# A selective-scan layer with routed experts: the chain ahead of the first scan cut into halves of 256 tokens, convolutions moved between the scans, and a new order in the tail

## What was changed

Ahead of the first scan, the step size, u, its transposes, rounding and stacking of chunk 0 are done for 256 tokens, then for the other 256; the first unit needs 128 tokens only and waits for the first 128-token copy. The convolutions of the second group, all but two of the first chunk's taps, and the sixth projection are issued between the first scans. VectorE's order at the start is new: small constants ahead of the patch sums, the second group's norm behind the first convolution. The skip term c * D is no longer a product with a diagonal on TensorE; VectorE adds it to the sum in PSUM. In the tail, the last norm stands ahead of the first gated product, ScalarE does two instead of five weight conversions ahead of the first silu, some rests of weights pass from GpSimd to VectorE, and the token weights stand ahead of the slot arithmetic, the last step of which now gives the signal to the scatter.

```diff
 # TensorE ahead of the scans
-            for n in range(IC):
-                project(n)
-            transposes(1)
-            pe.wait_ge(xnT_ok, 2 * G)
-            for n in range(IC, 2 * IC):
-                project(n)
...
-            for i in range(IC):
-                coefficients(0, i)
+            for n in range(IC):
+                project(n)
+            transposes(1)
...
+            coefficients(0, 0)
+            pe.wait_ge(xnT_ok, 2 * G)
+            project(3)
+            coefficients(0, 1)
+            project_first(4)
+            coefficients(0, 2)
+            project_second(4)
             time_step_product(0, 0)
             b_transposes(0)
             time_step_product(0, 1)
             b_copies(0)
-            u_transposes(0)
-            u_copies(0, 0)
+            first_transposes(0)
+            first_copies()
+            inputs(0)
+            first_transposes(1)
 # the new pieces on VectorE (ScalarE's first_linear, first_softplus and first_high are cut likewise)
+            def first_step(half):
...
+                tokens = slice(HALF * half, HALF * (half + 1))
+                dve.scalar_tensor_tensor(dt[0][:, 0, tokens], dt[0][:, 0, tokens], 0.0, u[:, 0, tokens],
+                                         ALU.max, ALU.add).then_inc(dt_ok if half else half_dt, 1)
+            def first_inputs(half):
...
+                dve.tensor_tensor(u[:, 0, tokens], dt[0][:, 0, tokens], hid[0][:, 0, tokens],
+                                  ALU.mult).then_inc(u_ok if half else half_u, 1)
+            def first_stacked(a):
+                dve.wait_ge(first_mm, a + 1)
+                dve.tensor_copy(stacked[:, 0, :, a, :], ps[:, 5 + a, :].rearrange("p (j c) -> p j c", j=BLOCKS)
+                                ).then_inc(first_ok, 1)
 # VectorE between the first scans
-            time_step(0, 0)
-            first_taps(1, 2)
-            third_tap(1, 2)
-            u_low_part(0)
-            time_step(0, 1)
-            fourth_tap(1, 2)
-            first_stacked(0)
+            b_split(0)
+            first_taps(1, 0)
+            first_step(0)
+            first_inputs(0)
+            dve.wait_ge(b_mm, 1)
+            dve.tensor_copy(b_copied[:, :, :, :], copied_b(0)).then_inc(b_copied_ok, 1)
+            diagonal(0, BUILT_BY_DVE[0])
+            first_low(0)
+            first_step(1)
+            first_inputs(1)
+            first_stacked(0)
+            first_stacked(1)
             diagonal(0, BUILT_BY_DVE[1])
             for n in range(UNITS):
                 scanned(n)
                 if n == 0:
-                    first_stacked(1)
+                    first_low(1)
+                    last_taps(1, 0)
+                if n == 1:
+                    rest_stacked()
                     diagonal(0, BUILT_BY_DVE[2])
-                if n == 1:
+                    first_taps(1, 1)
+                if n == 2:
+                    time_step(0, 1)
+                    diagonal(0, BUILT_BY_DVE[3])
+                if n == 3:
+                    last_taps(1, 1)
+                if n == 4:
                     u_low_part(1)
-                if n == 2:
-                    diagonal(0, BUILT_BY_DVE[3])
+                    first_taps(1, 2)
                 if n == 5:
+                    last_taps(1, 2)
...
+                if n == 6:
                     time_step(0, 2)
 # the skip term
+            def with_skip(z):
...
+                dve.scalar_tensor_tensor(ps[:, YBANK, :], hid[g][:, i, :], par[:, i, P_D:P_D + 1], ps[:, YBANK, :],
+                                         ALU.mult, ALU.add).then_inc(skip_ok, 1)
-                pe.matmul(ps[:, YBANK, :], diagD[:, i // 2, i % 2, :], hid[g][:, i, :], start=True, stop=True)
 # the tail on ScalarE
-            for v in range(4, 9):
+            for v in range(4, 6):
                 high_part(act, v)
             silu(0, 0)
...
-            high_part(act, 9)
+            for v in range(6, 8):
+                high_part(act, v)
...
             silu(1, 1)
+            high_part(act, 8)
+            high_part(act, 9)
 # the tail on VectorE
             second_rows()
+            normed(G + 1)
             gated(0, 0)
             x_low(2, 0)
-            normed(G + 1)
...
             one_hots()
+            token_weights()
             tile_counts()
             slots()
-            token_weights()
```

More of the change, by code:

```diff
@@ L262, in program @@
         stacked_ok = sem("stacked_ok")
+        half_ln = sem("half_ln")
+        half_dt = sem("half_dt")
+        half_end = sem("half_end")
+        half_u = sem("half_u")
+        half_uT = sem("half_uT")
+        half_high = sem("half_high")
+        half_low = sem("half_low")
+        first_mm = sem("first_mm")
+        first_ok = sem("first_ok")
         dt_mm = sem("dt_mm")
@@ L374, in low_at @@
         def low_at(s):
-            first = BY_POOL + 2 + 2 * (s - FIRST_STEP)
+            first = BY_POOL + 1 + 2 * (s - FIRST_STEP)
             return range(first, min(first + 2, len(HALVES)))
@@ L639, in diagonal_of @@
                     ALU.mult).then_inc(diag_pool, 1)
-            pool.wait_ge(dt_ok, 2)
-            diagonal_of(BUILT_BY_POOL[0])
-            inputs_of(pool, 0, 1)
+            pool.wait_ge(u_ok, 1)
+            for s in BUILT_BY_POOL[:2]:
+                diagonal_of(s)
             for n in range(UNITS):
                 weighted(pool, n)
-                if n < 3:
-                    diagonal_of(BUILT_BY_POOL[1 + n])
+                if n < 2:
+                    diagonal_of(BUILT_BY_POOL[2 + n])
+                if n == 2:
+                    inputs_of(pool, 0, 1)
                 if n == 6:
@@ L660, in _ @@
             pool.wait_ge(xn_ok, TPG * (G + 2))
-            for v in range(BY_POOL - 1, BY_POOL + 2):
-                low_part(pool, v)
-            pool.wait_ge(low_ok, BY_POOL + 2)
+            low_part(pool, BY_POOL - 1)
+            pool.wait_ge(low_ok, BY_POOL)
             pool.wait_ge(pos_ok, 1)
@@ L757, in dt_softplus, with first_linear, first_softplus, first_high @@
                     act.activation(u[:, i, :], u[:, i, :], ACT.Ln, bias=1.0).then_inc(lnp_ok, 1)
-            def first_step(i):
-                dt_linear(0, i)
-                dt_softplus(0, slice(i, i + 1))
+            def first_linear(half):
+                act.wait_ge(dt_mm, 1)
+                tokens = slice(HALF * half, HALF * (half + 1))
+                x = ps[:, step_bank(0, 0), tokens]
+                act.activation(dt[0][:, 0, tokens], x, ACT.Identity, bias=par[:, 0, P_DTB:P_DTB + 1])
+                chain(act.activation(u[:, 0, tokens], x, ACT.Abs, bias=par[:, 0, P_DTB:P_DTB + 1]))
+            def first_softplus(half):
+                part = u[:, 0, HALF * half:HALF * (half + 1)]
+                chain(act.activation(part, part, ACT.Exp, scale=-1.0))
+                act.activation(part, part, ACT.Ln, bias=1.0).then_inc(lnp_ok if half else half_ln, 1)
+            def first_high(half):
+                if half:
+                    act.wait_ge(uT_mm, 1)
+                else:
+                    act.wait_ge(half_uT, 1)
+                act.activation(u_high[:, 0, HALF * half:HALF * (half + 1)], first_u(half),
+                               ACT.Copy).then_inc(u_high_ok if half else half_high, 1)
             def u_high_part(z):
@@ L815, in _ @@
             act.activation(negA[:, :, :], par[:, :, P_A:P_A + N], ACT.Exp).then_inc(expA_ok, 1)
-            act.wait_ge(pads_ok, 1)
+            act.wait_ge(pads_ok, G)
             transposed_to_sbuf(act, 0)
-            for n in range(0, IC):
-                projected(n)
+            projected(0)
+            projected(1)
+            conv_silu(0)
+            projected(2)
             transposed_to_sbuf(act, 1)
-            for i in range(IC):
-                conv_silu(i)
-                projected(IC + i)
+            conv_silu(1)
+            projected(3)
+            conv_silu(2)
             act.preload_act_table_set("natural_log_exp_and_others")
-            first_step(0)
-            first_step(1)
+            projected(4)
+            first_linear(0)
+            first_softplus(0)
+            first_linear(1)
+            act.sem_inc(dt_lin, 1)
+            first_softplus(1)
             act.wait_ge(negA_ok, 1)
             act.wait_ge(starts_ok, 1)
-            act.wait_ge(end_ok, 1)
-            u_high_part(0)
+            act.wait_ge(half_end, 1)
+            first_high(0)
             for n in range(NH):
@@ L833, in _ @@
             last.then_inc(decay_ok, 1)
+            dt_linear(0, 1)
+            first_high(1)
+            act.wait_ge(end_ok, 1)
             for n in range(NH):
@@ L836, in _ @@
             last.then_inc(decay_ok, 1)
+            dt_softplus(0, slice(1, 2))
+            decays_of(1, lambda: dt_linear(0, 2))
+            projected(5)
             u_high_part(1)
-            decays_of(1, lambda: dt_linear(0, 2))
             u_stacked(1, 0)
@@ L976, in normed @@
```

(131 more changed lines are left out.)

102 lines of the change are left out of this document (61 added, 41 removed).

## The computation

```python
h = patches @ proj_w.T + proj_b + pos_emb
x = layernorm(h)
hidden, gate = split(x @ in_proj_w.T)                       # 384 channels each
c = silu(causal_conv4(hidden) + conv_b)                     # along the 64 tokens of an image
ts, Bm, Cm = split(c @ x_proj_w.T, [48, 64])
dt = softplus(ts @ dt_proj_w.T + dt_b); dt[last] *= alpha
state_t = exp(-exp(A_log) * dt_t) * state_(t-1) + dt_t * Bm_t * c_t     # 16 states per channel
y = ((state * Cm).sum(states) + c * D) * silu(gate); y[last] *= feature_gating
h = h + y @ out_proj_w.T
x = layernorm(h); logits = x @ gate_w.T                     # 8 experts, the best two, weights normalized
h = h + sum over the two experts of w_e * ffn_e(x) + ffn_shared(x)
```

## Baseline

| | before |
|---|---|
| median time | 380.62 us |
| the profiled execution's own time | 382.48 us |
| its span | 380.6 us |
| busy: TensorE / VectorE / GpSimd / ScalarE | 333.1 / 237.3 / 211.0 / 195.2 us |
| 48 scans (L1099) | 108.5 us, 2,272 ns each |
| 48 products with C (L577) | 114.3 us, 2,392 ns each |
| granted TensorE clock, 30 to 45 us / 45 to 60 / 60 to 75 / 75 to 90 | 0.93 / 0.50 / 0.78 / 1.00 |

### Its profile

One profiled execution on the slowest core, in us unless ns is written; L12 is line 12 of the kernel. 1 busy time (PEld: TensorE's weight loads), 2 busy tenths in 40 slices (PEclk: granted clock), 3 DMA queues, 4 the chain that ended last, 5 costly groups with the idle time before them and its releaser, 6 DMA issues.

```text
span 380.6 us, 6215 instructions
## 1 busy us (share of the span) xinstructions
PE 333.1 (88%) x1992; PEld 269.1 (71%) x1993; DVE 237.3 (62%) x367; ACT 195.2 (51%) x321; POOL 211.0 (55%) x162
## 2 busy tenths in 40 slices
PE   4898668999985989999896989988999999999960
PEld 4652357767775876788675868877888888888850
DVE  0569888889989998799994688833232322222210
ACT  0127576696994673776938397532233333333310
POOL 2152049898998997898954738700133333333333
PEclk9999755999996999999898599999899999999995
DMA  7980550000023503010999952251232333222122
GB/s 195 279 267 0 209 236 2 0 3 3 2 110 121 211 3 108 4 43 0 282 270 303 243 133 98 100 122 38 51 45 54 47 48 49 49 48 48 21 22 22
DMA packets 30184, 37.01 MB, mean 97 GB/s; under 512 B 6112, under 2 KB 26128, under 8 KB 29136
## 3 DMA queue, kind: packets, MB, share of 16 engines
q1 hardware_dynamic: 23536, 30.54, 27.7%
q0 software_dynamic: 4080, 4.39, 7.2%
q10 hardware_dynamic: 2544, 1.77, 2.0%
HBM read 28.29 MB, written 8.40 MB: 96 GB/s over the span
## 4 chain that ended last, share of the span: by engine, by line
PE 34%; DMA 26%; issue 11%; DVE 10%; POOL 10%; ACT 6%; POOLq 1%; SPq 1%; DVEq 0%; ACTq 0%
DMA out<-ysb,token_r 20%; PE ps L1582 7%; POOL states L577 5%; POOL rows_scratch L668 4%; DVE decays L1099 4%; PE ps L1560 4%; DMA c_all<-in_xT 3%; PE ps L1416 3%; PE ps L1421 3%; ACT decays L790 2%; PE ps L1737 2%; DMA xs<-rows_scratch 1%; PE ps L1433 1%; PE ps L1518 1%; PE ps L1475 1%
## 5 line engine op out<-in xcount | busy, mean ns | idle before, releaser
L577 POOL TENSOR_TENSOR states<-decays,c_all 128x1024 f32<-128x1024 f32 x48 | 114.3, 2392 | 17.0 <-DVE decays L1099 16.3
L1099 DVE TENSOR_TENSOR_SCAN decays<-decays,ps 128x1024 f32<-128x1024 f32 x48 | 108.5, 2272 | 12.6 <-PE ps L1560 9.3
L680 POOL DMA_INDIRECT out<-ysb,token_r x23 | 36.1, 1571 | 70.1 <-DMA out<-ysb,token_r 46.4
L790 ACT ACTIVATE decays<-dt,negA 128x504 f32<-128x504 f32 (+1 forms) x104 | 61.9, 676 | 3.7 <-POOL states L577 3.7
L1582 PE MATMUL ps<-ident,states 128*128 128x128 f32 x384 | 54.9, 288 | 2.7 <-DVE diagB L1019 1.5
L1298 DVE TENSOR_TENSOR hm<-ps,sa 128x512 f32<-128x512 f32 x31 | 21.4, 691 | 57.5 <-PE ps L1710 52.8
L1582 PEld LDWEIGHTS ps<-ident,states 128*128 128x128 f32 x384 | 43.3, 146 | 6.6 <-issue 2.1
L1560 PE MATMUL ps<-diagB,stacked_u 64*128 64x128 f32 x384 | 42.0, 313 | 6.3 <-DVE decays L1099 4.9
L1560 PEld LDWEIGHTS ps<-diagB,stacked_u 64*128 64x128 f32 x384 | 31.2, 202 | 22.5 <-issue 12.4
L902 ACT ACTIVATE sa<-ps 128x512 f32<-128x512 f32 x31 | 18.5, 596 | 55.8 <-PE ps L1710 55.7
L1737 PE MATMUL ps<-w,hT 128*128 (+1 forms) x248 | 46.6, 333 | 0.1
(11 more groups left out here) (197 smaller groups left out, 590.1 us busy)
## 6 DMA issues: line engine op xcount, KB each, us to landing
c_all<-c_scratch SPq DMA_DIRECT2D x8, 1024.0 KB, 4.7
w_raw<-in_w13T SPq DMA_DIRECT2D x9, 512.0 KB, 9.4
w_raw<-in_w13T SPq DMA_DIRECT2D x18, 256.0 KB, 9.4
w<-in_w2T SPq DMA_DIRECT2D x9, 384.0 KB, 12.2
xs<-rows_scratch SPq DMA_DIRECT2D x23, 128.0 KB, 2.4
rows_scratch<-zeros SPq DMA_DIRECT2D x5, 520.0 KB, 6.7
c_all<-in_xT SPq DMA_DIRECT2D x8, 256.0 KB, 10.0
out<-h SPq DMA_DIRECT2D x1, 576.0 KB, 3.5
```

Of the source, the lines that this page charges most:

```text
L577: pool.tensor_tensor(states[:, n % SLOTS, :].rearrange("p (n b s) -> p n b s", n=NH, b=2), decays[:, k % DBUF, t, :, :, :].rearrange("p b ...
L680: pool.indirect_dma_start(out=out_d, out_offset=bass.IndirectOffsetOnAxis(ap=token_r[:, r:r + 1], axis=0), in_=ysb[:, r, :], in_offset=Non ...
L790: return act.activation(decays[:, k % DBUF, tiles[0]:tiles[1], :, n, 1:], dt[g][:, i, tokens].rearrange("p (a b s) -> p a b s", b=2, s=S)[ ...
L1099: dve.tensor_tensor_scan(both, both, unit_banks(n).rearrange("p b n -> p (b n)"), 0.0, ALU.mult, ALU.add).then_inc(scan_ok, 1)
```

## On the chip

The kernel now needs 0.83% more time.

The changed kernel took 384.96 us (median of 11 runs, 382.98 to 388.22) beside 381.5 us of the kernel before (11 runs, 380.33 to 387.15). The ratio is 1.0083, with a 95% interval of 1.0042 to 1.0124: slower by 0.8%, about 3.2 us, where 374.5 us was forecast. The profiled execution took 387.11 us, among the slower ones of this kernel, with a span of 385.4 us, 4.8 us more than the span before.

A forecast was written before the change was run, and what follows sets the result against it. A chain without overlap bounds the start up to the first scan; TensorE, GpSimd and ScalarE in turn hold later units. 380.6 - 2 (scans) - 4.3 (tail) gives about 374.5 us, range 370.5 to 378.5.

The forecast's parts named there:

- The earlier start: Ahead of the first scan: coefficient copy at about 36 us, first scan near 46 us, 7 to 8 us earlier.
- Six scans and the work between them in 25 us: First six units: scans of 2.29 us plus about 11.5 us of other VectorE work; seventh scan near 71.5 us.
- TensorE's lower clock in the crowded first units: Rival: TensorE falls behind, shared-expert tiles set the routed loop's start, tail gain lost; about 383 us; slower given 0.05.
- Two microseconds kept from the scans: Scan units: 2 us kept of the earlier first scan, later units being held by TensorE, GpSimd and ScalarE in turn.
- The tail: After the scans: last normalization moved ahead of the gated product gains 3.3 us, token weights moved earlier 1 us.
- The skip term moved to VectorE: Scan units: the skip product leaves TensorE for VectorE, counted as nothing to 1 us.

## Review

### Why the prediction was wrong

The main cause of the slower kernel: the convolution taps that the change moved between the first six scans cannot run while GpSimd runs its product with C, and GpSimd starts that product when a scan ends, which is when VectorE comes to the taps. Ten taps took 17.1 us instead of 7.1 us; 8.2 of the 10.0 us too many were lost beside these products, the rest beside other work of GpSimd. With GpSimd's product of these six units cut to an eighth, the taps took 8.0 us, and the kernel went from a ratio of 1.0083 to one of 0.9915, 6.4 us; the same cut in the kernel before, whose taps stand ahead of the scans, gave 0.9979 with an interval that holds 1. Three products of that size that nothing reads, put beside taps in the kernel before, made each of three taps 2.27 us long instead of 0.75.

The Trainium skill says in "SBUF — State Buffer", section "Who interferes with whom", that VectorE and GpSimd share one pair of SBUF ports as an exclusive lock, and that a VectorE instruction with two SBUF inputs contends for it with a GpSimd instruction that reads SBUF. It adds that a VectorE instruction in a two-port mode contends for it too, and that whichever comes first holds the pair for its whole instruction. The trace agrees on the last three taps of a chunk, which have two SBUF inputs and took up to 2.77 us, and on the scans, with one input in PSUM: the one at 84.25 us took 2.23 us beside a product that had started at 83.75 us. The first tap, a scaling with one SBUF input, took up to 2.21 us; whether it ran in a two-port mode no view shows.

The trace of the kernel before already held such a case, in the norm at the end of the scans:

```profile
187.67 7.00 POOL L577 TENSOR_TENSOR states<-decays,c_all 128x1024 f32<-128x1024 f32 x3
...
191.48 3.31 DVE L972 TENSOR_SCALAR xn<-h,mv,rstd 128x192 f32<-128x192 f32 x2
...
194.97 0.67 DVE L972 TENSOR_SCALAR xn<-h,mv,rstd 128x192 f32<-128x192 f32 x2
```

Two scalings beside the last products took 3.31 us, the next two, behind them, 0.67 us.

Point by point:

- **The earlier start, forecast at 7 to 8 us with the coefficient copy near 36 us and the first scan near 46 us:** right, if a little under. The copy stands at 35.85 us and the first scan at 46.86 us, 6.8 us earlier than before.
- **Six scans and the work between them in 25 us, so that the seventh scan starts near 71.5 us:** this step failed. It took 34.5 us, and the seventh scan started at 81.39 us. Each tap was priced at 0.55 or 0.75 us, from records ahead of the first scan, where GpSimd was idle or ran small scalings of 0.5 to 0.8 us. A price holds only beside the neighbours it was measured with; the taps' new neighbour is a product of 2.4 us per unit. The seventh scan missed its forecast by 9.9 us, and the taps took 10.0 us too many. The rest of the step was sized well: six scans, the smaller tasks at 4.3 us and the taps at their old price make 25.1 us.
- **TensorE's lower clock in the crowded first units, named, together with a lost gain in the tail, as the way to a slower kernel of about 383 us:** half right. The clock stayed at 1.2 GHz until 72.8 us instead of 66.7 us. It is not the main cause, but it hid behind it: with the products cut short the clock still rose only at 70.7 us, and the seventh scan started at 75.92 us and not at 71.5, with 3.4 us of waits of VectorE for TensorE and for the copy of its transposes. The two limits overlap, so they don't add up. The tail's gain was not lost, and that 383 us lies near the measured 384.96 us is luck.
- **Two microseconds kept from the scans:** not seen even where the taps are hardly blocked. With short products the changed kernel stands at 0.9915, and the tail's change alone, in the kernel before, at 0.9912. The work ahead of the scans and between them then brings nothing that these runs can tell from zero, give or take some 2 us.
- **The tail, forecast at 4.3 us:** right in mechanism. Alone it gave 3.4 us (interval 2.1 to 4.7 us); the last norm follows the inverse deviation directly, and the shared-expert tiles did not take the gain back. From the last inverse deviation to the scatter the changed kernel needs 15.3 us instead of 19.8. The tail met the same hold: behind the moved norm a rounding remainder of VectorE with two SBUF inputs now runs beside a product of GpSimd and took 2.00 us instead of 0.42. In the profile of the changed kernel 1.7 us more passed between the last scan and the inverse deviation; 1.28 us of it VectorE waited for TensorE, whose clock stood at 0.50 from 199.1 to 205.9 us.
- **The skip term moved to VectorE, counted as nothing to 1 us:** not run alone. Its six instructions took 0.73 to 0.76 us each; one operand is in PSUM, and none was lengthened, although all six ran beside products of GpSimd.

The forecast's own sums were slightly off (46 and 25 make 71 and not 71.5 us, 380.6 - 2 - 4.3 makes 374.3), which changes nothing here. The sum in ratios: 0.9912 for the tail, 1.0083 for all, so everything ahead of the tail cost a factor of 1.0173, about 6.6 us, where 2 us of gain were forecast; 6.4 us went away when GpSimd's products were cut short. What remains open: whether the taps ahead of the first scan, with the chain in halves, would be worth it. The one run of that kind (382.73 us, ratio 1.0019, interval 0.9972 to 1.0066) also put the sixth projection ahead of the first transposes, where it ran at the lower clock for 4.1 us, and six taps directly ahead of the first scan, which started at 55.3 us though its input products had ended at 51.14 us.

### What to carry to other kernels

Before moving elementwise work of VectorE between other tasks, look at what GpSimd does at that moment: in these traces a tap or a scaling that read all its inputs from SBUF cost there the rest of GpSimd's product besides most of its own time (2.2 to 2.8 us instead of 0.55 to 0.75), while one with an input in PSUM cost what it did. The wait stands inside VectorE's busy time, so compare the mean duration of one form between two places, not the idle columns. A lead won at the start is worth only what the first stage behind it can take.

### What the runs showed of the hardware

- The hold goes both ways: in the first seven units of the changed kernel, GpSimd's product took 2.35 to 2.38 us three times, with a VectorE instruction that reads PSUM ahead of it, and 2.73 to 2.80 us four times, when a tap or a step-size pass with two SBUF inputs had started before it (the pass at 62.21 us, the product at 62.37 us, 2.73 us long).
- Holding up VectorE cost more than the hold. Three products of GpSimd beside the taps of the kernel before held them up by 4.6 us, yet the first scan started 7.6 us later (61.22 against 53.63 us), and the kernel lost 7.9 us by the ratio. TensorE had to wait for the taps and the silu behind them (0.84 and 1.71 us between its coefficient products), and its granted clock fell to 0.50 at 44.2 us, ahead of the step-size products, and rose at 74.9 us (before: 42.9 us, behind them, and 66.7 us). The coefficient copy stood 5.0 us later than before, the copy of B behind it 7.6 us later (51.21 against 43.62 us): TensorE's two pairs of step-size products, 1.12 us a pair at 2.4 GHz before, now took 2.07 us a pair at 1.2 GHz.
